# Second norm of a transformer block done two tiles at a time, with its weight tiles split in another order

**Trace summary.** The page is one execution under the profiler, slowest core; times in us unless marked ns, Lnnn a source line. Parts: engine busy times, 40 slices in busy tenths (PEclk is TensorE's granted clock), DMA queues, the critical chain, the costliest instruction groups (busy, mean ns, idle before and its releaser), DMA issues.

```text
span 235.6 us, 4551 instructions
## 1 busy us (share of the span) xinstructions
PE 217.5 (92%) x1474; PEld 186.9 (79%) x1474; DVE 149.8 (64%) x333; ACT 117.7 (50%) x233; POOL 122.8 (52%) x112
## 2 busy tenths in 40 slices
PE   3999999999999999999877999999999999999930
PEld 2787777788899999997766888888988898888920
DVE  2499998999978989798976693463333343343310
ACT  3577777736847566687133524433344434443220
POOL 3233322563799999989445004654645564463222
PEclk9999999999999999999998899999999999999995
DMA  6975354022223345350024102222432244322311
GB/s 206 321 254 199 113 141 153 0 67 70 67 89 100 127 156 159 90 175 29 0 83 154 56 0 47 45 46 47 64 73 46 47 57 65 59 45 27 42 23 22
DMA packets 12916, 20.97 MB, mean 89 GB/s; under 512 B 2048, under 2 KB 7808, under 8 KB 12896
## 3 DMA queue, kind: packets, MB, share of 16 engines
q1 hardware_dynamic: 9248, 15.71, 20.6%
q0 software_dynamic: 3648, 4.98, 13.4%
HBM read 16.10 MB, written 4.59 MB: 88 GB/s over the span
## 4 chain that ended last, share of the span: by engine, by line
PE 77%; DVE 11%; DMA 3%; issue 2%; ACT 2%; POOL 2%; POOLq 1%; ACTq 0%; SPq 0%; DVEq 0%
PE bankQ L245 7%; PE bankQ L247 7%; PE bankQ L246 7%; PE bankR L378 6%; PE bankP L245 6%; PE bankS L245 6%; PE bankP L247 6%; PE bankP L246 6%; PE bankS L247 6%; PE bankS L246 6%; PE bankR L564 3%; PE bankR L416 2%; PE bankP L349 2%; PE bankS L534 2%; DMA out_dram<-probs,tok 2%
## 5 line engine op out<-in xcount | busy, mean ns | idle before, releaser
L1444 POOL DMA_INDIRECT out_dram<-probs,tok x19 | 30.4, 1600 | 52.2 <-ACT probs L819 38.9
L1426 POOL TENSOR_TENSOR reg<-raw,reg 128x768 fp32r<-128x768 f32 x16 | 30.9, 1938 | 3.6 <-ACT reg L768 3.2
L1435 POOL DMA_INDIRECT probs<-x2d,tok x19 | 20.3, 1068 | 13.6 <-ACT tok L810 9.0
L245 PE MATMUL bankS<-reg,hT 128*128 x76 | 21.6, 284 | 1.8 <-DVE hT L1223 1.8
L1223 DVE TENSOR_TENSOR hT<-bankR,hT 128x512 fp32r<-128x512 f32 x19 | 13.1, 690 | 15.1 <-ACT hT L803 15.1
L819 ACT ACTIVATE probs<-bankS,wgt_tab 128x256 f32<-128x256 f32 x14 | 6.6, 474 | 32.2 <-DMA out_dram<-probs,tok 18.3
L246 PE MATMUL bankS<-reg,hT 128*128 x76 | 21.5, 283 | 0.0
L247 PE MATMUL bankS<-reg,hT 128*128 x76 | 21.5, 283 | 0.0
L1214 DVE TENSOR_TENSOR gT_lo<-bankS,gT_hi 128x256 fp32r<-128x256 f32 x19 | 8.0, 422 | 20.7 <-ACT gT_hi L789 20.7
L1394 POOL TENSOR_TENSOR w_lo<-raw,w_hi 128x512 fp32r<-128x512 f32 (+1 forms) x8 | 9.7, 1216 | 19.2 <-ACT w_hi L691 16.3
L245 PE MATMUL bankP<-reg,gT_hi 128*128 x40 | 17.8, 445 | 0.0
(11 more groups left out here) (266 smaller groups left out, 677.9 us busy)
## 6 DMA issues: line engine op xcount, KB each, us to landing
raw<-ffn_dram SPq DMA_DIRECT2D x18, 384.0 KB, 3.2
raw<-kvq_dram SPq DMA_DIRECT2D x6, 384.0 KB, 4.8
probs<-wo_dram SPq DMA_DIRECT2D x8, 256.0 KB, 2.7
x_sb<-x_dram SPq DMA_DIRECT2D x1, 1024.0 KB, 8.1
x2d<-xn SPq DMA_DIRECT2D x8, 128.0 KB, 1.7
out_dram<-x_sb SPq DMA_DIRECT2D x8, 128.0 KB, 1.8
raw<-kvq_dram SPq DMA_DIRECT2D x2, 256.0 KB, 3.5
probs<-x2d,tok POOLq DMA_INDIRECT x19, 2.9
```

The source lines that it names most:

```text
L245: eng.matmul(acc, l_hi, r_hi, start=start, stop=False, **kw)
L1426: pool.tensor_tensor(lo, raw[:, m % RS, :], hi.bitcast(F32), ALU.subtract).then_inc(wf_lo, 1)
L1435: pool.indirect_dma_start(out=x_blk[:, i % 4, :], out_offset=None, in_=x2d[:, :], in_offset=bass.IndirectOffsetOnAxis(ap=tok[:, i:i + 1], ...
L1444: pool.indirect_dma_start(out=out[:, :], out_offset=bass.IndirectOffsetOnAxis(ap=tok[:, i:i + 1], axis=0), in_=y_blk[:, i % 4, :], in_offs ...
```

**Timings so far.**

| what | value |
|---|---|
| median of three runs | 237.75 us |
| profiled execution, its own time | 237.34 us |
| its span | 235.6 us |
| mean granted TensorE clock | 0.982 |

**Reference program.**

```python
# x (4, 256, 256): 1024 tokens of 256 values; ctx (4, 64, 128)
x = x + tanh(g_xattn) * attention(layernorm(x), ctx, Wq, Wk, Wv, Wo)   # 16 heads, 64 keys
x = x + tanh(g_ffn) * moe(layernorm(x))

def moe(xt):                                    # xt (1024, 256)
    probs = softmax(xt @ gate_w.T)              # 4 experts
    weight, idx = top_k(probs, 2)
    combine = zeros(1024, 4).at[rows, idx].add(weight)
    y = sum(combine[:, e:e+1] * swiglu(xt, w1[e], w3[e], w2[e]) for e in range(4))   # hidden 512
    return y + swiglu(xt, sw1, sw3, sw2)        # shared, hidden 256

def swiglu(xt, wu, wg, wd):
    return silu(xt @ wu.T) * (xt @ wg.T) @ wd.T
```

**Modification.**

- The second norm (`scale_x2`, `normal_x2`, `turn_x2`, `split_x2`, `gate_logits`, `read_logits`) takes two tiles per call; the pair's turn is one tile of 512 columns, and its scale needs one more small operation on GpSimd. The calls are placed half a step to a step later in every engine's list.
- `split_x` of the first norm gets the same layout and one subtraction instead of two.
- The high and low half of an expert's weight tile lie side by side, and the 18 weight tiles are loaded and split in the order `WORDER`, in which their places come free; ScalarE and GpSimd take them at other points of their lists.
- The stores of the normalized tokens go two tiles at a time.

```diff
@@ -38,6 +38,8 @@
+NPAIR = NT // 2
+WORDER = [0, 1, 2, 3, 4, 5, 6, 13, 14, 7, 8, 9, 15, 16, 17, 10, 11, 12]
@@ -153,9 +156,7 @@
-        WE = JE * FFC
-        e_all = reg[:, 0:NE * 2 * WE].rearrange("p (e n) -> p e n", e=NE)
-        e_hi, e_lo = e_all[:, :, 0:WE], e_all[:, :, WE:]
+        e_all = reg[:, 0:NE * JE * 2 * FFC].rearrange("p (e n) -> p e n", e=NE)
@@ -193,7 +194,7 @@
-        x2t_ps = [bankS[:, int(n == NT - 2), 0:D] for n in range(NT)]
+        x2t_ps = [bankS[:, int(m == NPAIR - 1), :] for m in range(NPAIR)]
@@ -225,7 +226,7 @@
-        x2_st = [sem(f"x2_st{i}") for i in range(2)]
+        x2_st = sem("x2_st")
@@ -282,11 +283,11 @@
-                sp.dma_start(raw[:, s, :], ffn[m]).then_inc(ffn_ld[s], 16)
-            def store_x2(n):
-                sp.wait_ge(xn2_ok, n + 1)
-                sp.dma_start(x2d[cols(n), :], xn2[:, n % 2, :]).then_inc(x2_st[n % 2], 16)
+                sp.dma_start(raw[:, s, :], ffn[WORDER[m]]).then_inc(ffn_ld[s], 16)
+            def store_x2(m):
+                sp.wait_ge(xn2_ok, 2 * m + 2)
+                sp.dma_start(x2d[2 * m * P:2 * (m + 1) * P, :].rearrange("(t p) d -> p t d", p=P), xn2[:, :, :]).then_inc(x2_st, 16)
@@ -315,15 +316,16 @@
             load_ffn(3)
             load_ffn(4)
             load_ffn(5)
-            load_ffn(6)
-            load_ffn(7)
+            for m in range(6, 11):
+                load_ffn(m)
             store_x2(0)
-            for n in range(1, 6):
-                load_ffn(2 * n + 6)
-                store_x2(n)
-                load_ffn(2 * n + 7)
-            store_x2(6)
-            store_x2(7)
+            for m in range(11, 16):
+                load_ffn(m)
+            store_x2(1)
+            for m in range(16, NM):
+                load_ffn(m)
+            store_x2(2)
+            store_x2(3)
             for n in range(NT):
                 sp.wait_ge(xf_ok, n + 1)
                 sp.dma_start(out[cols(n), :], xtile(n)).then_inc(base_st, 16)
@@ -434,33 +436,39 @@
                     attend(n, q)
                     if n + 1 < NT:
                         turn_p(n + 1, q)
-                    if q == 0 and n >= 2:
-                        gate_logits(n - 2)
-            def turn_x2(n):
-                pe.wait_ge(xn2_ok, n + 1)
-                if n == NT - 2:
+                    if q == 0 and n == 4:
+                        gate_logits(0)
+                    if q == 0 and n == 5:
+                        turn_x2(1)
+            def turn_x2(m):
+                pe.wait_ge(xn2_ok, 2 * m + 2)
+                if m == NPAIR - 1:
                     pe.wait_ge(x1_ok, NT)
                 else:
-                    wait(pe, lg_rd, min(n, NT - 2))
-                for k in range(KD):
-                    mm = pe.transpose(x2t_ps[n][:, k * P:(k + 1) * P], xn2[:, n % 2, k * P:(k + 1) * P], ident[:, :])
+                    wait(pe, lg_rd, m)
+                for t in range(2):
+                    for k in range(KD):
+                        c = (k * 2 + t) * P
+                        mm = pe.transpose(x2t_ps[m][:, c:c + P], xn2[:, t, k * P:(k + 1) * P], ident[:, :])
                 mm.then_inc(x2_ps, 1)
-            def gate_logits(n):
-                pe.wait_ge(x2_lo, n + 1)
-                for k in range(KD):
-                    for i, half in enumerate((xT_hi, xT_lo)):
-                        mm = pe.matmul(x2t_ps[n][:, 0:2 * NE], half[:, k, cols(n)], gw[:, k, :], start=k + i == 0, stop=k + i == KD)
+            def gate_logits(m):
+                pe.wait_ge(x2_lo, m + 1)
+                for t in range(2):
+                    for k in range(KD):
+                        for i, half in enumerate((xT_hi, xT_lo)):
+                            mm = pe.matmul(x2t_ps[m][:, t * 2 * NE:(t + 1) * 2 * NE], half[:, k, cols(2 * m + t)], gw[:, k, :],
+                                           start=k + i == 0, stop=k + i == KD)
                 mm.then_inc(lg_ps, 1)
             def shared_up(u, mat):
                 hf, j = divmod(u, JS)
                 t = slice(hf * 4 * P, (hf + 1) * 4 * P)
-                pe.wait_ge(x2_lo, 4 * hf + 4)
+                pe.wait_ge(x2_lo, 2 * hf + 2)
                 wait(pe, s_gate, u - 1)
                 for k in range(KD):
                     c = slice((mat * KD + k) * P, (mat * KD + k + 1) * P)
@@ -608,44 +616,40 @@
             attend_and_turn(0)
             pe.wait_ge(xt_lo, 3)
+            scores(4)
             turn_x(3)
-            scores(4)
             attend_and_turn(1)
-            pe.wait_ge(xt_lo, 4)
-            turn_x2(0)
             pe.wait_ge(gwlo_ok, 1)
             for n in range(2, 5):
                 scores(n + 3)
+                if n == 3:
+                    turn_x2(0)
                 attend_and_turn(n)
-                turn_x2(n - 1)
             attend_and_turn(5)
             attend(6, 0)
-            turn_x2(4)
             turn_p(7, 0)
+            gate_logits(1)
             attend(6, 1)
             turn_p(7, 1)
-            gate_logits(4)
             attend(7, 0)
-            turn_x2(5)
             attend(7, 1)
+            turn_x2(2)
             pe.wait_ge(wf_lo, JS)
             pe.wait_ge(x1_ok, NT - 1)
             shared_up(0, 0)
             places(0)
             shared_up(0, 1)
-            gate_logits(5)
-            turn_x2(6)
+            gate_logits(2)
             pe.wait_ge(pt_lo, 2 * NT)
             shared_up(1, 0)
-            turn_x2(7)
+            turn_x2(3)
             shared_up(1, 1)
-            gate_logits(6)
+            gate_logits(3)
             shared_up(2, 0)
             shared_up(2, 1)
-            gate_logits(7)
             shared_down(0)
             shared_down(1)
             token_table(0)
@@ -727,8 +731,8 @@
             def split_x(b):
...
-                act.copy(xT_hi[:, :, b * TPB * P:(b + 1) * TPB * P].rearrange("p k (t n) -> p t k n", n=P),
-                         turn_ps.rearrange("p (t k n) -> p t k n", t=TPB, k=KD)).then_inc(xt_hi, 1)
+                act.copy(xT_hi[:, :, b * TPB * P:(b + 1) * TPB * P],
+                         turn_ps.rearrange("p (k n) -> p k n", k=KD)).then_inc(xt_hi, 1)
             def exponent(n):
@@ -740,31 +744,34 @@
-            def normal_x2(n):
-                act.wait_ge(mrneg2_ok, n + 1)
-                if n >= 2:
-                    act.wait_ge(x2_ps, n - 1)
-                    act.wait_ge(x2_st[n % 2], 16 * (n // 2))
-                act.activation(xn2[:, n % 2, :], xtile(n), ACT.Identity, bias=mrneg2[:, n:n + 1], scale=rstd2[:, n:n + 1]).then_inc(xn2_ok, 1)
-            def split_x2(n):
-                act.wait_ge(x2_ps, n + 1)
-                act.copy(xT_hi[:, :, cols(n)], x2t_ps[n].rearrange("p (k n) -> p k n", k=KD)).then_inc(x2_hi, 1)
-            def split_w(m):
-                s = m % RS
-                act.wait_ge(ffn_ld[s], (m // RS + 1) * 16)
+            def normal_x2(m):
+                act.wait_ge(mrneg2_ok, m + 1)
+                wait(act, x2_ps, m)
+                wait(act, x2_st, 16 * m)
+                for n in (2 * m, 2 * m + 1):
+                    act.activation(xn2[:, n % 2, :], xtile(n), ACT.Identity, bias=mrneg2[:, n:n + 1], scale=rstd2[:, n:n + 1]).then_inc(xn2_ok, 1)
+            def split_x2(m):
+                act.wait_ge(x2_ps, m + 1)
+                act.copy(xT_hi[:, :, 2 * m * P:2 * (m + 1) * P], x2t_ps[m].rearrange("p (k n) -> p k n", k=KD)).then_inc(x2_hi, 1)
+            def split_w(i):
+                s, m = i % RS, WORDER[i]
+                act.wait_ge(ffn_ld[s], (i // RS + 1) * 16)
...
...
+                    first = 2 * FFC * (m - JS)
+                    last = first + 2 * FFC - 1
+                    if first < NB * REG:
+                        act.wait_ge(sc_ps, TPB * (min(last, NB * REG - 1) // REG + 1))
+                    if last >= NB * REG:
+                        act.wait_ge(pv_ps, TPB * (last // REG - NB + 1))
...
-                    act.wait_ge(*((sc_ps, 2 * TPB + e * TPB) if e < NE - 1 else (pv_ps, 2 * TPB)))
-                    if e == NE - 2:
-                        act.wait_ge(pv_ps, TPB)
-                    to = e_hi[:, e, j * FFC:(j + 1) * FFC]
+                    to = e_all[:, e, j * 2 * FFC:j * 2 * FFC + FFC]
...
             def raise_e(h):
@@ -852,56 +859,62 @@
             split_p(0, 1)
             split_x(2)
+            split_w(2)
             exponent(2)
+            split_w(3)
+            split_p(1, 0)
             normal_x(3)
-            split_w(2)
-            split_p(1, 0)
-            split_w(3)
             split_p(1, 1)
+            split_w(4)
+            exponent(3)
             split_x(3)
-            exponent(3)
-            split_w(4)
-            normal_x2(0)
             split_w(5)
             split_p(2, 0)
-            for n in range(2, 5):
-                split_p(n, 1)
-                split_x2(n - 2)
-                exponent(n + 2)
-                split_w(2 * n + 2)
-                normal_x2(n - 1)
-                split_w(2 * n + 3)
```

(171 more changed lines are left out.)

**Effect.** The kernel now needs 2.1% more time.

| | before | after |
|---|---|---|
| median | 236.6 us (4 runs: 235.19, 235.45, 237.75 and 276.47) | 240.94 us (4 runs, 240.39 to 241.67) |
| profiled execution, its own time | 237.34 us | 240.39 us |
| its span | 235.6 us | 238.4 us |
| mean granted clock | 0.982 | 0.974 |

The ratio of after to before is 1.0206, with a 95% interval of 1.012 to 1.0292: slower, by about 2%, and the interval leaves open on which side of 2%. The ratio compares the means, without the run of 276.47 us, and the ratios of the experiments are not quotients of the medians either. The kernel before varies by itself: of its 44 executions beside the experiments, 16 had a mean clock of 0.981 to 0.985 and took, all but one, 237.3 to 238.1 us; the others had 0.986 or more and took 235.0 to 236.8 us. The profiled one is of the former kind and lost its clock at 128 to 132 us (0.57).

A forecast was written before the change was run, and what follows sets the result against it. TensorE was taken to bound the kernel to about 105 us; from 105 to 118 us it waits, with GpSimd late. Gains 0.80 + 0.2 + 0.3 = about 1.3 us, from 235.19 to 237.75 before, gave 236.0 us (232.5 to 239.0).

The forecast's parts named there:

- Regrouping the norm on GpSimd, the copies on ScalarE or the subtractions on VectorE therefore pays nothing: Up to about 105 us: TensorE is busy nearly all of a step, so relieving the other engines gains 0 there.
- The last three splits are over before VectorE splits the shared hidden values: Between 105 and 118 us: weight splits running 6.86 us after the last scale end earlier, saving 1.55 us in VectorE's chain.
- wait of 0.80 us: TensorE's wait between 105 and 118 us, ending the chain through VectorE's subtraction: forecast to go, counted as 0.80 us.
- that of 0.41 us: TensorE's wait ahead of the one of 0.80 us: half forecast to go, counted as 0.2 us.
- the 1.3 us: Forecast gain, 105 to 118 us: 0.80 + 0.2 + 0.3 for small gaps; by chance up to 1 us more.
- The wait of 1.22 us: TensorE's wait hanging on the token table, then ScalarE and VectorE in turn: all moves earlier, the 1.22 us stays.
- The last pair's turn waits for both tiles: Ahead of the 0.80 us wait: the pair is split only when both tiles are normal, so part of 0.41 us stays.
- The strongest way to the other side: ScalarE waits about 3 us for a pair's scale; TensorE stalls 1 to 2 us in two or three steps; 241 us.
- The chance of 0.08: Forecast chance that the whole kernel gets slower by over 2%.
- The halves side by side only change a stride: After 134 us: the weight halves' layout changes nothing in the time.

**Why the prediction was wrong.**

The forecast was 236.0 us, within 232.5 and 239.0; measured were 240.94 us against 236.6 before. The main cause is the new order of calls in the lists of GpSimd and ScalarE; the pairing, the layout and the order of the weights together cost nothing once that order is mended. GpSimd scales the probabilities of tiles 6 and 7, and the last pair's scale, only behind weight splits of 1.8 us each; ScalarE normalizes the first pair ahead of a copy of tile 3's probabilities, and so stood 3.66 us for a scale. TensorE waited 0.54, 1.01 and 1.94 us, and its granted clock was down to half behind the last wait (mean 0.67 from 100 to 110 us). With both lists mended (those three GpSimd calls ahead of the splits, ScalarE's first pair behind the copy) the same operations took 235.68 us, a ratio to before of 0.9951 (0.9917 to 0.9984). With only GpSimd's calls mended it was 236.71 us, with only ScalarE's 237.05 us: against 235.68 either fault alone costs 1.0 to 1.4 us, the two together 5.3 us.

- *"Regrouping the norm on GpSimd, the copies on ScalarE or the subtractions on VectorE therefore pays nothing" up to 105 us.* This is the step that failed. That other engines can't pay there was taken to mean that they can't cost there. The sum counted GpSimd's work, which did shrink (122.8 to 118.4 us busy), and not when its results came. Before, GpSimd had scaled tile 7 by 97.2 us and TensorE turned it from 97.6 us: 0.4 us of slack in a list with splits of 1.8 us. One split put ahead of that scaling in the kernel before, and nothing else, made a wait of 3.27 us and 240.41 us against 236.57; 2.19 us of the delay was the split's own wait for ScalarE.
- *The last three splits are over before VectorE splits the shared hidden values, whose subtraction returns from 2.24 us to 0.69.* Right. It took 0.68 and 0.69 us after the change and TensorE's wait of 0.80 us was gone; so was that of 0.41 us, of which half had been forecast. Of the 1.3 us summed from these, 0.6 us showed in the time once the order was mended (235.68 against 236.31 us beside it), with new waits of 0.3 to 0.4 us for VectorE and ScalarE. The Trainium skill ("SBUF — State Buffer", section "SBUF: two separate sides") says that a VectorE operation with two inputs in SBUF and a GpSimd operation that reads SBUF exclude each other at a shared port. The trace agrees: this subtraction, with both inputs in SBUF, took 2.24 us beside GpSimd's splits, while the multiplication of the same size that reads PSUM took 0.68 us beside them.
- *The wait of 1.22 us stays.* Right: 1.07 us.
- *The last pair's turn waits for both tiles.* It waited for something larger that the first waits had hidden. With the two scalings alone ahead of the splits the kernel took 238.19 us, and TensorE waited 2.03 us for the last pair: VectorE's statistics were there at 107.2 us, but the last weight split came first, and the scale at 111.3 us. With the scale ahead of that split the wait was 0.26 us.
- *The strongest way to the other side: ScalarE waits for a pair's scale before it copies the next probabilities, and the kernel takes 241 us.* The mechanism was met in part, and the time of 241 us partly by luck, for neither the scalings behind splits nor the clock was in it. ScalarE did stand 3.66 us, VectorE behind it 4.13 us. With ScalarE's first pair alone moved behind the copy the kernel took 237.05 us, so this hold carried much of the loss; but the wait of 1.92 us before tile 7 stayed, and only the length of the low clock behind it went down (0.83 instead of 0.67 from 100 to 110 us). The hold itself goes back to GpSimd's list: the pair's statistics were there at 70.9 us, its scale at 75.2 us, with the rest of one weight split and all of a second between them. Moving that scale alone was not tried. The two causes are not additive: GpSimd's three moves alone brought back 4.2 us (240.94 to 236.71), ScalarE's alone 3.9 us, both together 5.3 us. The chance of 0.08 was too low for a hold that the price in the same sentence (3 us against a step of some 7 us) made plausible.
- *The clock.* It stood in no term. From 100 to 110 us a mean of 0.67 leaves out 3.3 us of full clock, as much as the waits of 3.49 us together. The Trainium skill ("TensorE: Matmul & The Clock Gate", Terms) puts the penalty at the time below full times the share of the clock taken away, which for some 6.6 us at half is 3.3 us, an estimate; the window gives the same. In the profiled executions TensorE came to the first matmul on the experts' turned hidden values 3.2 us later than before (141.17 against 137.97 us); from 60 us up to it TensorE had idled 6.7 us against 4.8, and lost 3.4 us of full clock against 1.7. So waits and clock have about equal parts in it. But a low stretch does not always cost its full clock: with ScalarE's order alone mended, executions with a mean clock of 0.980 to 0.983 took 237.0 to 237.3 us, and those with 0.987 or more 236.9 to 237.6 us.
- *The halves side by side only change a stride.* No sign against it: from the first matmul on the turned hidden values of block 0 to the end it took 97.6 us before (137.97 to 235.6), 97.2 us after (141.17 to 238.4) and 97.3 us with all four moves (136.19 to 233.5). So the whole loss lies ahead of it. The layout was not tried alone, nor was the order of the weights.

What stays open: why the low stretch was shorter with ScalarE's order alone than after the whole change, with nearly the same last wait; why the two faults together cost so much more than the sum of both; and how much of the 3.3 us is new on average, since over a third of the executions of the kernel before (16 of 44) also have a mean clock of 0.985 or less.

**What to carry to other kernels.**

An engine that is never the bottleneck still has deadlines: before a list is reordered, read for each result that the bottleneck engine consumes how long it is ready ahead of its use (here 0.4 us), and place bulk work such as weight splits behind it. A call put ahead delays it by its own wait as well: here 1.8 us of work came with 2.19 us of waiting for ScalarE. A saving in busy time on such an engine says nothing of that. And when one wait is mended, look for the next: here the last pair's wait of 2.03 us showed only once the earlier ones were gone.

**What the runs showed of the hardware.**

- A short wait of TensorE can cost twice. After 1.94 us of idle time behind one of 1.01, the granted clock was at 0.50 (1.2 GHz) for 100 to 106 us; the 8-column gate matmuls started 0.21 us apart there, and 0.11 us apart at full clock. After a single wait of 3.27 us it was low for 3 us. After one of 2.03 us (tiles 6 and 7 scaled ahead of the splits) the profiled execution kept full clock, and after one of 2.09 us (tile 7 alone) it did not; of the 21 executions of these two kernels two had a mean clock of 0.974 and took 240.0 and 240.2 us, the others 0.987 or more and 237.3 to 238.6 us.
- GpSimd's smallest operations are stretched too when VectorE compares large tables in SBUF: the same power over two columns took 0.71 us alone and 1.79 us beside such a comparison of 1.22 us, and a multiplication of 0.22 us took 1.06 us beside one of 1.23 us.
